# Masks of the score maxima: copied into PSUM by ScalarE instead of multiplied in by TensorE

## The edit

Steps `pre0..pre7` are new for self, cross and l2: ScalarE copies the mask of both halves, once for each of two heads, into the PSUM banks, and the score products of `max` accumulate onto the copy (no start). A bank is then taken by ScalarE's step and given back by VectorE's maximum. Since a product accumulates only where the bank was written before, TensorE writes all four banks once at the beginning, and in l2's exponential steps, which fill only 192 of 256 columns with a start, it adds a small product (`set_bits`) on the other 64. The first loads are reordered (the folding weights first; mask, tokens and biases after the first features), the ones in two of the key stacks are written later, GpSimd makes the mask of self before it spreads the values, and CHAIN, BESIDE, SETUP_STEPS and ORDER are new.

```diff
+PRIMED_MAX = ('self', 'cross', 'l2')
+PRIMED_EXP = ()
 CHAIN = (
...
+    "self.loadxt self.ksplit self.q self.qsplit self.pre0 self.max0 self.pre2 self.max2 self.pre1 self.max1 "
...
+def primer(key):
+    b, l, step = key
+    if step[:3] == "max" and l in PRIMED_MAX:
+        return b, l, "pre" + step[3:]
...
+        def unit_to_fill(pe, key, half):
+            before = primer(key)
+            if before is None:
+                return wait_free_unit(pe, key, half)
+            pe.wait_ge(primed, T * PRIME_NO.place[before] + half + 1)
+            n = T * UNIT_NO.place[before] + half
+            return unit_psum[n % UNIT_BUFS], unit_filled[n % UNIT_BUFS]
...
# SyncE, the first loads
+            load_setup(0).then_inc(fold_loaded, 16)
...
+                        if b == 0:
+                            sp.dma_start(m_in[:], ms_tok[b]).then_inc(m_loaded, 16)
+                            sp.dma_start(x_in[:], x_tok[b]).then_inc(x_loaded, 16)
+                            sp.dma_start(pv("bo_self"), params[:, 0:E]).then_inc(setup_loaded, 16)
+                            load_setup(1).then_inc(setup_loaded, 16)
...
# ScalarE
+            def prime(key):
+                b, l, step = key
+                if l == "l2":
+                    masked = neg_band
...
+                else:
+                    masked = neg[l][b % SLOTS]
+                    act.wait_ge(negs, NEG_NO.upto((b, "self", "inputs" if l == "self" else "negc")))
+                n = width(l)
+                for t in range(T):
+                    bank, _ = wait_free_unit(act, key, t)
...
+                    a_.copy(bank[:, :, 0:n], twice(masked[:, t, 0:n], n)).then_inc(primed, 1)
...
# TensorE
+            def set_bits(rest, n):
+                pe.matmul(rest, ident_b[:], twice(ident_b[:, 0:n], n), start=False, stop=False, skip_group_check=True)
 
             def scores_for_max(key):
...
-                masked = neg[l][b % SLOTS] if l in neg else None
+                masked = neg[l][b % SLOTS] if l in neg and l not in PRIMED_MAX else None
                 n = width(l)
                 for t in range(T):
-                    bank, filled = wait_free_unit(pe, key, t)
+                    bank, filled = unit_to_fill(pe, key, t)
                     if masked is not None:
...
                     for i in range(2):
                         h = 2 * u + i
                         last = pe.matmul(bank[:, i, 0:n], queries[0:ROWS, h, t * P:(t + 1) * P],
                                          keys[0:ROWS, 0 if l == "l2" else h, columns(l, t)],
-                                         start=masked is None, stop=masked is None or i == 1)
+                                         start=l not in neg and i == 0, stop=i == 1, skip_group_check=True)
...
             def scores_for_exp(key):
...
+                    if masked is not None and l == "l2":
...
+                        set_bits(bank[:, :, n:S], S - n)
...
-            run(SCHEDULE)
+            pe.wait_ge(fold_loaded, 16)
+            setup_step((B, "setup", "fold"))
+            pe.wait_ge(const_ready, 1)
+            pe.wait_ge(zeroed, 1)
+            for bank in unit_psum:
+                pe.matmul(flatten(bank[:]).rearrange("p (a n) -> p a n", a=4), ident_b[:],
+                          ident_b[:].unsqueeze(1).broadcast_to((P, 4, P)), start=True, stop=True).then_inc(units_open, 1)
+            run([key for key in SCHEDULE if key != (B, "setup", "fold")])
```

More of the change, by code:

```diff
@@ L83 @@
 MIXES = 4
+PRIMED_MAX = ('self', 'cross', 'l2')
+PRIMED_EXP = ()
 CHAIN = (
[3 rows of a table removed]
-    "self.values self.mix0 self.mix1 self.outT self.proj self.ln self.lnb self.lnT cross.q cross.qsplit cross.max0 "
[14 rows of a table removed]
[4 rows of a table added]
+    "self.mix0 self.outT self.proj self.ln self.lnb self.lnT cross.q cross.qsplit cross.pre0 cross.max0 cross.pre2 "
[15 rows of a table added]
 )
 BESIDE = (
-    "self.loadc self.loadct self.loadx self.loadm self.inputs self.ctxln self.loadm2 l2.keys l2.ksplit self.negc "
+    "self.loadc self.loadct self.loadx self.loadm self.inputs self.loadm2 self.ctxln l2.keys l2.ksplit self.negc "
     "self.ctxlnb self.ctxnT cross.ksplit l1.keys l1.ksplit l3.keys l3.ksplit "
@@ L120 @@
 SETUP_STEPS = (
-    "par0 par1 fold wo_self wo_cross par5 columns_l1 turn_wo par4 par6 row_l2 par7 par8 columns_l3 row_l1 row_l3 "
-    "turn_bo par3 par2 bg wg "
+    "fold par0 par1 wo_self wo_cross par2 columns_l1 par6 par7 par5 par4 turn_wo columns_l3 row_l2 row_l1 turn_bo "
+    "row_l3 bg par3 wg par8 "
 ).split()
 ORDER = (
-    "0ssAAA1A0As00s1sAABAsB0000A100BA000B01s0020BA00s00B011s0A010011A100001000s1110s10111s0110s120C10B10C"
-    "s1B11101B101111B0CC2020100100s0C0s0001Cs00220C01022210B020220B00B202010212220220s2222010100s11020101"
@@ L127 @@
[L127 to L156, removed]
@@ L157 @@
-    "fdefffddefdddfddfefdedfddffedOOdddeddeddfdefffeddffffffefffffffefdfffffffdfffeefeffdfefdefeefdfffedd"
-    "effdffddfdPeePfeeffeedeffeefefffefeeffeffeefffefPdffPfffffefefffeffefeffeeffeeefffffeffffffeffffffff"
-    "ffffffffffeffffffffffffffffffffffffffffffffffffffffffffffffff"
+    "sA0AAsAs000AA0sAsBA02000B000B01AA000000000s1010B00001ss020A0B000s0001B00B10011B1s1101Bs100A11C1B0111"
+    "0s1B1A0101s111s1C11000001101110s100sC1s000C0C010002001C120100100201s22B2122202021B10000020D222021200"
@@ new lines @@
+    "122220210222201C00C111021D21CC1s012102111021110D1C2101201221121A110100A10211100121111211s1001C120100"
+    "12102011120002C120200011000000110B22B001020222010201212222022202220222122212212221212122121122010112"
+    "01221121021100E21100200210120E0C1011Cs01021000012100201000212D02111000000000111011200121111012110111"
+    "101A101111212201A11110221012212012120121202202BB2212222212020020220020102000210020001220000001110202"
+    "0222022212222022202221210222000222D222222201D12212112012102010111D233112331121203333C313C2211113D321"
@@ new lines @@
+    "1D33D11313321312303E3323131133333313231231E32ED1E122212432D2324334433223ED2142243422434432224244E442"
+    "E2443222443224434324424444F34241344E44E42434443E4324334343334333323423E2F24333F434333F42444353F44445"
+    "333343442343G434343544GF45344344534334534535533F553D5D34333445444F3F45455453F5445355554F35455F454545"
+    "555553453F45553355543345333453335545343553434334333E5553555E3533535543553555454F5H5F3553555453445544"
+    "43545445554545354443545445444445455354433435434533543335333533343354353454533DD33445343444H445343333"
@@ new lines @@
+    "45444434444345E4344444E34444444544544455453545455453543345544553535455445555355535534G53443434444444"
+    "5434344354334433344434543433343543G3544334333543354335533453554555345333554GG55G4GG3435HG53555H336HH"
+    "575455666H55555547536666H6665H566655566G6567675656665666667F7767675H777557F66656666777777H5G77657576"
+    "76777677377H7575H775755775776755575575775656555765775555555G56557777767I75767757777I7H777J7577577767"
+    "I76H77577I76577I67656767566765668767686756866686766668766866666766868876688788J6878666778856677GG786"
@@ new lines @@
+    "866878678876876888788867688887786876777I67867II88II7878I777786I668767666766766788776667I768676878666"
+    "76668767888788886788887888I68888I8867877688788777678888767878778876778786767878686788687688668668678"
+    "7787777877H787866H787666766887G6G7666787666668766668676768667888678667876888668786888887886766788867"
+    "87J7677677678778778787676676668776686776767667766867686676666887766678668I8I6876688678J88J78J6887686"
+    "8886a869889878J9988K8888888889989889K9898Ka89898698968998J9J99J899899K8999KJ99a99J8998898K8989888987"
@@ new lines @@
+    "89a998899888K89KaaKL89a8a88a9aa889a88aJaa8a89aLa8Ka9aaaa98aaa8Laa9aaaK89a98a99a899aL89989899L8Lb99aa"
+    "9L99aKa9a9b9ab9bK999b8b99bbbb9LbbbbLab9Maa999bab999bbLa99bbabMb9ab9b9b9ab9Lb9aa899aa99ba9bbbb9b9baJ9"
+    "abaa9Jbaa9abaL9aaabaa9baaaabaLaab99baaaba9ab999aaa9ba9a9b9ba99aa9a99baLbbab99Lb9abb9abbabbNbabbb99ba"
+    "9b9b9b9baab9abbabKbbKa99ababb9bMb9bbba9bba9a9bbba9babaabaa9b9a9ab99ba99baa9baababaaaaa9bab9aa99ab999"
+    "ab999bJ999999J99a9999M9b9bN9b9a99bba9bba9bbbb9b9baba9bbabbbbbb9bba9aba9aaabbaaaa9aaab9aa9aaKaaKbLaab"
@@ new lines @@
+    "aaa9a99Laaaaaa9a9a9aba9a99ba9b99a9a9a99b9b9bb9b9b9aba9a99bbbba99b9bbabbbb9abba9bb9bbbb9bbbbb9b9bbab9"
+    "a9a9aabMb9cabaaabaaMcccaNbaMbaa9cacbacacbcacbacacMcab9cacMaacacccbaacbcMcbNMacccccacccabcccbccababcb"
+    "cNbcMbbcccMabcabbbcbcbbbNacbNcaccbbcaccbcbNdcccbcbbNccbccbccObbccccObdcNdccccMcdcccMcbcccOcbcbdOdcdc"
+    "cddbdcdbcNccdcbddbacddbdddcOeddccdededecdOddeceeceebedcedddeddddddcceeeededceddceeedeceedePeeeNdedec"
+    "eNdeecOdeeceedccceOcccPcddbceOcedcdcedcddcdcddddedcddecOdcOdcdcOceecddcOcdeddecdceddddcddecdeeddedec"
@@ new lines @@
+    "ddPeecdecdeedededeceNedeNcedccdeccdceeecdecccMcceMccdcceececddeecdeeeecdececccedccecdcedccecececcecc"
+    "ddecdccddcedecededdccdcdeceedddccdeOdOPdddeddcddccdccecdccccecddeccccdccddcedeedeeccececeeccecedceec"
```

(113 more changed lines are left out.)

## The computation

```python
# self, cross (energy / 16), per sequence
energy = jnp.einsum('nqhd,nkhd->nhqk', q, k)
energy = jnp.where(mask == 0, jnp.float32(-1e+20), energy)
attn = jax.nn.softmax(energy / jnp.sqrt(jnp.float32(E)), axis=-1)
out = jnp.einsum('nhqk,nkhd->nqhd', attn, v).reshape(N, Sq, E)
# l2: one key head, keep = (j >= i - 64) & (j < i + 65)
scores = jnp.where(keep[None, None], scores, NEG)
probs = jax.nn.softmax(scores, axis=-1)
...
```

## Where the time went without the edit

| | before |
|---|---|
| timed runs, median (lowest to highest) | 2439.34 us (2434.39 to 2440.61) |
| profiled execution: its time / its span | 2438.73 us / 2436.6 us |
| PE busy | 2335.1 us (96%) |
| PEld busy | 1752.9 us (72%) |
| DVE busy | 1605.8 us (66%) |
| ACT busy | 1156.1 us (47%) |
| POOL busy | 520.9 us (21%) |
| mean granted TensorE clock | 0.983 |

### Its profile

One profiled execution on the slowest core, in us unless ns is written; L12 is line 12 of the kernel. 1 busy time (PEld: TensorE's weight loads), 2 busy tenths in 40 slices (PEclk: granted clock), 3 DMA queues, 4 the chain that ended last, 5 costly groups with the idle time before them and its releaser, 6 DMA issues.

```text
span 2436.6 us, 50842 instructions
## 1 busy us (share of the span) xinstructions
PE 2335.1 (96%) x18862; PEld 1752.9 (72%) x18862; DVE 1605.8 (66%) x3312; ACT 1156.1 (47%) x2405; POOL 520.9 (21%) x1120
## 2 busy tenths in 40 slices
PE   7999999999998999999989999999999999999976
PEld 4777777777776676777857677777778677776654
DVE  7758577766857666576775675767775767577522
ACT  3444454554444545445364554455454544545522
POOL 4211112322212221131212321112231212122100
PEclk9999999999999999999999999999999999999988
DMA  7322122322312133121212231221232212221100
GB/s 225 108 85 58 45 72 55 102 59 56 81 40 53 47 85 88 45 61 51 60 45 79 77 86 27 67 71 50 70 87 58 75 32 73 54 64 41 47 17 18
DMA packets 164243, 159.22 MB, mean 65 GB/s; under 512 B 17824, under 2 KB 162720, under 8 KB 162976
## 3 DMA queue, kind: packets, MB, share of 16 engines
q1 hardware_dynamic: 164000, 155.97, 23.5%
HBM read 35.71 MB, written 4.19 MB: 16 GB/s over the span
## 4 chain that ended last, share of the span: by engine, by line
PE 70%; issue 15%; DVE 6%; ACT 2%; POOL 2%; POOLq 2%; DVEq 1%; DMA 1%; SPq 1%; ACTq 0%
PE work L1081 15%; PE work L1072 12%; PE unit L1142 8%; PE unit L1114 8%; PE out L1166 7%; PE unit L1110 5%; PE unit L1138 4%; DVE neg_max L957 3%; PE work L1063 2%; PE work L1281 2%; ACT probs L741 1%; PE unit L1134 1%; PE work L1311 1%; POOL resid L616 1%; PE out L1169 1%
## 5 line engine op out<-in xcount | busy, mean ns | idle before, releaser
L957 DVE TENSOR_REDUCE neg_max<-unit 128x2 f32<-128x512 f32 (+1 forms) x1280 | 765.6, 655 | 244.3 <-PE unit L1114 234.4
L741 ACT ACTIVATE probs<-unit 128x512 f32<-128x512 f32 (+1 forms) x1280 | 643.5, 586 | 348.5 <-PE unit L1142 345.5
L1081 PE MATMUL work<-par,hidden_t 128*128 128x256 f32 x1792 | 416.9, 383 | 5.4 <-ACT hidden_t L696 4.4
L1081 PEld LDWEIGHTS work<-par,hidden_t 128*128 128x128 f32 x1792 | 332.8, 190 | 56.1 <-ACT hidden_t L696 8.1
L1114 PE MATMUL unit<-key_stack,query_stack 96*128 96x256 bf16 x2048 | 357.3, 276 | 16.6 <-issue 8.6
L1142 PE MATMUL unit<-query_stack,key_stack 99*128 99x256 bf16 x2048 | 352.4, 277 | 8.7 <-DMA query_stack<-max_rows 6.0
L1072 PE MATMUL work<-tok_t,par 128*128 128x256 f32 x1408 | 333.2, 385 | 2.1 <-ACT tok_t L696 1.8
L1114 PEld LDWEIGHTS unit<-key_stack,query_stack 96*128 96x128 bf16 x2048 | 190.4, 99 | 138.5 <-DVE neg_max L957 23.7
L1072 PEld LDWEIGHTS work<-tok_t,par 128*128 128x128 f32 x1408 | 260.0, 192 | 37.7 <-ACT tok_t L696 3.6
L1166 PE MATMUL out<-probs,values 128*17 128x256 f32 x4096 | 255.6, 383 | 1.1 <-ACT hidden_t L752 1.1
L1142 PEld LDWEIGHTS unit<-query_stack,key_stack 99*128 99x128 bf16 x2048 | 190.7, 99 | 78.1 <-ACT probs L741 18.1
(11 more groups left out here) (163 smaller groups left out, 3357.2 us busy)
## 6 DMA issues: line engine op xcount, KB each, us to landing
query_stack<-query_pieces SPq DMA_DIRECT2D x480, 128.0 KB, 2.4
key_stack<-key_pieces SPq DMA_DIRECT2D x384, 128.0 KB, 2.4
tok_t<-in_x_features SPq DMA_DIRECT2D x16, 256.0 KB, 2.8
c_in<-in_ctx SPq DMA_DIRECT2D x16, 256.0 KB, 2.9
ctx_t<-in_ctx_features SPq DMA_DIRECT2D x16, 256.0 KB, 3.1
x_in<-in_x SPq DMA_DIRECT2D x16, 256.0 KB, 3.0
m_in<-in_mask_self SPq DMA_DIRECT2D x16, 256.0 KB, 3.1
m_in<-in_mask_cross SPq DMA_DIRECT2D x16, 256.0 KB, 3.0
```

What stands on the lines that cost most here:

```text
L741: a_.activation(probs[:, n % PROB_BUFS, k, :, 0:width(l)], bank[:, :, 0:width(l)], ACT.Exp, scale=SCALE[l]).then_inc(exped, 1)
L957: v.tensor_reduce(neg_max[:, n % HALVES, t, 2 * (u % 4):2 * (u % 4) + 2], bank[:, :, 0:width(l)], AX.X, ALU.max, negate=True).then_inc(max ...
L1081: last = pe.matmul(bank[:, t, :], src[:, t * P:(t + 1) * P], weight, start=(n == 0), stop=(n == len(parts) - 1))
```

## Measured

The kernel now needs 2.3% less time.

The changed kernel takes 2378.44 us (median of five runs, 2377.57 to 2389.43) beside 2439.34 us for the kernel before on the same chip: a ratio of 0.977, 95% interval 0.9755 to 0.9781, or 61 us less. The profiled execution is the slowest of the five (2389.43 us); the other four lie within 4 us of each other.

A forecast was written before the change was run, and what follows sets the result against it. The prediction took TensorE, busy 96% of the span, to bound the kernel. 2439 - 141 (products off TensorE) + 30 (given back as waits) - 5 (start) = 2323 us; it predicted 2320 us, range 2285 to 2375.

The forecast's parts named there:

- 141 us: On TensorE: 113 us of self and cross mask products and 42 us of band ones removed, 14 us of bit-setting products added.
- comes off the time nearly one for one: In the steady part: what leaves TensorE shortens the kernel about equally, as long as the other engines keep up.
- 30 us given back: New TensorE idle time, 30 us: copies come between a bank's freeing and its products, and a waiting copy holds up exponentials.
- 386 busy us in 400: In the middle, 1200 to 1600 us: TensorE busy 386.48 of 400 us, ScalarE at about half, so TensorE bounds.
- VectorE stays at 1606 us: VectorE over the whole kernel: its busy time is unchanged by the change, at 1606 us.
- neither binds alone: Neither ScalarE, rising from 1156 to about 1610 us, nor VectorE at 1606 us bounds the changed kernel by itself.
- the bound: ScalarE's 768 copies into PSUM, at 592 ns for 512 columns, add at most 455 us.
- The start: Where the first loads and the ones move: may win about 5 us.
- The strongest way to the other side: Copy, products and maximum in series starve TensorE 0.2 us per primed half, 154 us, cancelling the gain; slower was given 0.07.

## Afterwards

### Why the prediction was wrong on the size

**The direction and the mechanism were right.** The prediction said that TensorE bounds the kernel and that the mask products for the maxima, 0.22 us for 512 columns, are worth 141 us to it, 14 us for the added bit-setting products already taken off. The kernel did get faster, by 61 us, and not without that: with the new order and loads alone, the masks still on TensorE, it took 2454.4 us, 17.6 us more than the kernel before. The sizes of the products were right too: by the start times in the traces TensorE's products take 136 us less after the change, and a bit-setting product takes 0.06 us.

**The step that failed is "comes off the time nearly one for one", with 30 us given back.** 2439 less 141 would be 2298 us; the kernel takes 2378, so 80 us were given back, and the time lies 3 us outside the range. The term that the prediction set at 30 us was 80.

**The main cause of the measured outcome: 141 us less work on TensorE, of which over half is given back whether the masks are copied or not, mostly as pauses in which TensorE waits for the other engines.** With the mask products simply left out of the kernel before, in its own order and with no copy, 155 us of products were gone and the kernel gained 61 us (2377.28 beside 2438.2 us). The pauses between TensorE's products (the distance from one start to the next, beyond what products of that shape usually keep) rose from 193 to 282 us there, and from 193 to 262 us in the changed kernel, in the profiled executions. The waits that grew most are those for a free bank: without mask products and without copies, the weight loads that take the banks waited 71.2 us for VectorE's maxima instead of 35.1, and 30.2 us for ScalarE's exponentials instead of 10.5. The prediction took it from TensorE's 386 busy us in 400 that little of its time depends on the others. But a busy TensorE had been covering their pace. Each half of a masked step used to occupy TensorE for 0.44 us and now for 0.22, while VectorE needs 0.68 us for its maximum as before, so 0.46 instead of 0.24 us of other work are needed beside each maximum to hide it. That is a working-out from these three times, and no run isolates it.

**How much of it is VectorE's pace isn't settled.** With maxima over every fourth column, 0.29 instead of 0.68 us each, the changed kernel took 2343.96 us, 34 us less. That isn't VectorE's part of the 80 us, since the layers without a mask gained as well: the wait of their scores for the maxima fell from 27.0 to 2.3 us, and it had been 23.7 us before the change. TensorE's pauses were still 230 us, 36 more than before the change, and the kernel before was not run with short maxima. "VectorE stays at 1606 us" and "neither binds alone" were true of the sums; they don't show the wait for each bank.

**The copies were charged with too much.** The prediction gave them all of its 30 us, as waits for banks. With neither copies nor masks in the new order the kernel took 2363.0 us, so copies cost 15 us in all. Copies of 16 instead of 256 columns a head, with the same hand-over, took 2371.5 us, 8.5 us above none at all. How the 15 us divide into ScalarE's time and the hand-over isn't settled: copies of nearly full length that no one waits for took 2385.6 us, but there the turning of the maxima was changed too, which may account for up to 25 us. In any case they are not the bulk of the 80 us. So the 71.4 us that the weight loads wait for copies in the trace is no price of the copy: take the copies away, and much of the same wait is for the maximum behind them (49.8 us, beside 27.0 with the copies). The copies' time itself was below the bound: 359 us of ScalarE instead of at most 455. A copy that waits for its bank leaves ScalarE idle just before it, 56.4 us in all and up to 8.3 us at a time. The Trainium skill says in "PSUM — Partial Sum Buffer", section "Engine vs sequencer instructions", that ScalarE's queue is strictly first in, first out; this idle time agrees with it.

**The granted clock took up to about 11 us more.** In the profiled run before it was 0.983 on average, 41 us lost of 2437 against full speed; in the runs after it was 0.972 to 0.979, and with 0.978 52 us of 2376 are lost. This is an estimate that counts the lower clock as lost time even where TensorE waits. In the profiled execution, the slowest of five at 0.972, it was 20 us by the start times. In the first 100 us, where TensorE was busy for 81.5 us instead of 83.3, it was granted 0.76 of full speed instead of 0.91 in that execution: longer stretches at 1.2 instead of 2.4 GHz. The prediction had no term for it.

**The start won less than 5 us.** The first product comes 2.5 us earlier, the first score product 0.57 us.

In sum 2298 + 15 (copies) + 11 (clock) leaves 54 us for TensorE's other waits. No run divides them further. In the trace other short waits of TensorE grew as well, as that of the products that turn (transpose) the maxima, for the pieces that GpSimd makes (weight loads: 10.0 us before, 19.2 after).

**The strongest way to the other side did not come.** It had the four banks starve TensorE by 0.2 us for each of 768 primed halves, 154 us, ending near 2450 us. All pauses of TensorE together grew by 69 us in the trace. That the other sequences' work hides the rest of the banks' slow turn is an inference.

**The new order fits the kernel without the products.** With the mask products on TensorE it is 17.6 us slower than the old order. Without them it takes 2363.0 us, and the old order 2377.28 us, or about 2391 us with the 14 us (an estimate) of bit-setting products that only the new one has: some 28 us better. So in the old order the change would probably have given back still more; the copies were not run in that order.

### What to carry to other kernels

An engine that is busy 96% of the span hides the pace of the engines that it works with; when a quarter of a microsecond per buffer is taken off it, the wait for the next engine in the loop can appear in its place, so cost a saving per buffer (what fills it, what drains it) and not by the engine's sum. The cheap bound is to leave the work out altogether: here that gained 61 of 155 us in the old order (74 us in the new one), and doing the masks elsewhere, with all else the same, can't be expected to bring more. A wait that the trace puts on a new instruction isn't that instruction's price; take the instruction away and see whether the wait moves to what stood behind it. And an edit that shortens something everywhere, as the maxima were shortened here, needs the same edit on the kernel before: part of what it wins may have been there to win all along.

### What was not expected of the hardware

ScalarE's copy into PSUM costs about 0.8 ns a column beyond a base of some 0.17 us: 195 ns for 32 columns, 595 for 512, so (595 - 195) / 480 = 0.83 ns. Score products that follow a copy by ScalarE into their bank keep their spacing (four of 256 columns from 1002.94 us, the next product at 1003.39, so 0.11 us each). An added bit-setting product takes 0.06 us in the trace. The Trainium skill, "PSUM — Partial Sum Buffer", section "The four PSUM rules", says that only TensorE sets the bits that decide between adding and overwriting, which is what these products are for; no run here leaves them out beside the copies, so none shows the rule itself.
